# Projection bias added by GpSimd in the first stage, and ten filler products before the first transpose

### Which function is being tuned?

```python
xn = _layernorm(x)
x = x + gnn(xn, src, dst, w, W1, W2, W3) + mix(xn[None], Wq, Wkv, Wproj, bproj)[0]
x = x + ffn(_layernorm(x)[None], router_w, w1, b1, w2, b2)[0]

def mix(x, Wq, Wkv, Wproj, bproj):          # linear attention, 8 heads
    ...
    out = attn.transpose(0, 2, 1, 3).reshape(B, N, C)
    return jnp.einsum('bnc,oc->bno', out, Wproj) + bproj
```

### What does the change do?

The bias addition moves from GpSimd's loop of the aggregation into its loop of the first stage, three tiles behind `keep`, and its load is counted by the semaphore that GpSimd waits on at tile 2. TensorE runs ten products of zeros into a spare bank before the first transpose.

```diff
+BIAS_LAG = 3
...
-            sp.dma_start(bp[:], a["bp"]....to_broadcast([TP, D])).then_inc(mix_in, 16)
+            sp.dma_start(bp[:], a["bp"]....to_broadcast([TP, D])).then_inc(b2_in, 16)
...
+            def bias(t):
+                pool.wait_ge(xn_added, t + 1)
+                nc.gpsimd.tensor_tensor(xb[:, t, :], xb[:, t, :], bp[:], ALU.add).then_inc(bp_added, 1)
...
                 if t == 2:
-                    pool.wait_ge(b2_in, 16)
+                    pool.wait_ge(b2_in, 32)
...
+                if t >= BIAS_LAG:
+                    bias(t - BIAS_LAG)
                 if t % J == J - 1 and t // J >= 1:
                     split_z(t // J - 1)
+            for t in range(NT - BIAS_LAG, NT):
+                bias(t)
...
-                if t == 0:
-                    pool.wait_ge(mix_in, 32)
-                    pool.wait_ge(xn_added, NT)
-                nc.gpsimd.tensor_tensor(xb[:, t, :], xb[:, t, :], bp[:], ALU.add).then_inc(bp_added, 1)
...
             zero(ctx_ps[1], True)
+            keep_clock(m1, 10)
             transpose(0)
...
-                        pe.wait_ge(mix_in, 32)
+                        pe.wait_ge(mix_in, 16)
```

More of the change, by code:

```diff
@@ L424, in _ @@
             sp.dma_start(b2own[:], a["b2"].rearrange("e (q f) -> (e q) f", f=NX * D // P)).then_inc(b2_in, 16)
-            sp.dma_start(bp[:], a["bp"].rearrange("(a d) -> a d", a=1).to_broadcast([TP, D])).then_inc(mix_in, 16)
+            sp.dma_start(bp[:], a["bp"].rearrange("(a d) -> a d", a=1).to_broadcast([TP, D])).then_inc(b2_in, 16)
             sp.dma_start(wp, a["WpT"].rearrange("(k p) h -> p k h", p=P)).then_inc(mix_in, 16)
```

### Where does the old version spend its time?

How to read it: one execution, slowest core, us unless ns; L and a number is a source line. 1 busy time by engine, 2 the same in 40 slices (tenths; PEclk the granted TensorE clock), 3 DMA queues, 4 the chain that set the end, 5 groups by cost and what they waited for, 6 DMA issues and landing times.

```text
span 440.1 us, 9960 instructions
## 1 busy us (share of the span) xinstructions
PE 408.4 (93%) x3193; PEld 323.3 (73%) x3193; DVE 321.4 (73%) x878; ACT 265.2 (60%) x645; POOL 206.2 (47%) x242
## 2 busy tenths in 40 slices
PE   1989899997999999999999999788999999999985
PEld 0878687876777777777755657555999999899875
DVE  3587959958899999999727555666777776666662
ACT  1757565576787888888825614623777776444442
POOL 6054778258235554455400213572454454545454
PEclk9999999999999999999999988759999999999999
DMA  8938210007599999998996931124466556557660
GB/s 205 188 81 255 73 27 2 3 1 149 102 175 170 154 163 177 146 176 174 171 211 206 333 88 62 61 100 128 141 198 193 181 176 159 164 177 176 178 184 24
DMA packets 112258, 63.08 MB, mean 143 GB/s; under 512 B 88545, under 2 KB 102762, under 8 KB 112206
## 3 DMA queue, kind: packets, MB, share of 16 engines
q1 hardware_dynamic: 105022, 47.12, 50.8%
q0 software_dynamic: 6368, 14.47, 9.4%
q10 hardware_dynamic: 816, 0.85, 0.8%
HBM read 22.96 MB, written 21.44 MB: 101 GB/s over the span
## 4 chain that ended last, share of the span: by engine, by line
PE 60%; DVE 16%; issue 9%; DMA 7%; POOL 5%; ACT 2%; SPq 1%; DVEq 0%; POOLq 0%
PE bank L1665 10%; PE bank L1676 10%; PE bank L1416 5%; DVE region_a L975 5%; PE bank L1366 4%; PE bank L1428 4%; PE bank L1331 4%; PE bank L1459 4%; PE bank L1340 3%; PE bank L1654 3%; DMA region_a<-xs_next 2%; PE bank L1578 2%; PE bank L1347 2%; DMA out<-region_a 2%; PE bank L1564 1%
## 5 line engine op out<-in xcount | busy, mean ns | idle before, releaser
L720 ACT CAST region_a<-bank 128x500 bf16<-128x500 f32 (+1 forms) x119 | 72.4, 671 | 15.7 <-PE bank L1366 14.8
L1665 PE MATMUL bank<-region_a,region_c 128*128 128x128 f32 x496 | 65.7, 275 | 0.0
L1676 PE MATMUL bank<-region_c,region_a 128*128 128x256 f32 x248 | 63.7, 379 | 0.0
L1665 PEld LDWEIGHTS bank<-region_a,region_c 128*128 128x128 f32 x496 | 60.3, 191 | 0.3
L818 ACT ACTIVATE region_a<-bank,region_c 128x128 f32<-128x128 f32 x124 | 39.0, 366 | 32.5 <-PE bank L1665 32.5
L1127 DVE COPY region_c<-region_w 128x1026 f32 x62 | 43.2, 697 | 20.1 <-issue 18.6
L981 DVE TENSOR_TENSOR region_a<-iota,locs 128x3200 bf16<-128x3200 bf16 x25 | 54.5, 2182 | 0.0
L1366 PE MATMUL bank<-region_a 128*128 128x125 bf16 x625 | 53.0, 219 | 1.5 <-ACT region_a L720 1.4
L1366 PEld LDWEIGHTS bank<-region_a 128*128 128x128 bf16 x625 | 42.2, 101 | 13.5 <-ACT region_a L720 3.2
L655 POOL DMA_INDIRECT xs_next<-region_a x31 | 32.6, 1051 | 38.9 <-DVE region_a L1289 36.7
L642 POOL DMA_INDIRECT xs<-rows,slot_i x25 | 25.0, 999 | 53.9 <-ACT rows L764 38.3
(11 more groups left out here) (246 smaller groups left out, 789.9 us busy)
## 6 DMA issues: line engine op xcount, KB each, us to landing
region_a<-xs_next SPq DMA_DIRECT2D x31, 259.0 KB, 3.0
region_w<-in_w SPq DMA_DIRECT2D x4, 1024.0 KB, 9.8
region_a<-xs SPq DMA_DIRECT2D x31, 131.0 KB, 2.4
rows<-in_x SPq DMA_DIRECT2D x5, 560.0 KB
xs_next<-null SPq DMA_DIRECT2D x8, 259.0 KB, 4.3
xs_next<-null SPq DMA_DIRECT2D x1, 1554.0 KB, 10.9
xs<-null SPq DMA_DIRECT2D x8, 131.0 KB, 3.2
xs<-null SPq DMA_DIRECT2D x1, 786.0 KB, 7.5
```

The source lines that it names most:

```text
L720: nc.scalar.copy(to, count_bank(n)[:, 0:w * TP].rearrange("p (c t u) -> p c t u", c=w, t=NT)).then_inc(adj_done, 1)
L1665: last = nc.tensor.matmul(hid_ps[c % 2][:, f * P:(f + 1) * P], wc[:, c % 3, k * D + f * P:k * D + (f + 1) * P], xT[:, c % 2, k * P:(k + 1) ...
L1676: last = nc.tensor.matmul(y_ps[c % 2][:, 0:D], hT[:, c % 2, f * P:(f + 1) * P], wc[:, c % 3, (2 + f) * D:(3 + f) * D], start=False, stop=( ...
```

### What were the times without the change?

| what | before |
| --- | --- |
| median of 3 runs | 441.68 us |
| profiled execution: time, span | 441.83 us, 440.1 us |
| mean granted TensorE clock | 0.971 |
| busy over the span: TensorE, VectorE, ScalarE, GpSimd | 408.4, 321.4, 265.2, 206.2 us |
| busy, 165 to 190 us: TensorE, VectorE, DMA share | 24.38, 24.83 us of 25; 1.01 |
| GpSimd idle before its first gather of rows (38.57 us), and of windows (56.90 us) | 2.64 us, 3.48 us |
| a filler product of a later stage (128 x 512 bf16), median | 379 ns |

### What happened to the run time?

Change in run time: -1.0%.

The changed kernel took 437.1 us (median of five runs, 436.35 to 438.39) against 442.03 us for the kernel before on the same chip: a ratio of 0.9897 on record, 95% interval 0.9872 to 0.9922 (the two medians divided give 0.9888, inside it). In a second comparison, run later beside other kernels, the ratio was 0.9895 (0.9855 to 0.9934). The profiled execution spans 435.2 us against 440.1 us.

The account below looks back on a forecast made before the run. The prediction took the aggregation as paced by VectorE and TensorE nearly together (24.83 and 24.38 us busy of 25). Its terms, 1 + 2.3 = 3.3 us off, gave 438.7 us against 441.68, range 435.8 to 441.6.

Parts of the forecast that it names:

- Head start: Start of the kernel: ten fillers warm TensorE and the first tile gets back 1.5 to 2 us, less any overrun.
- Loss of half the head start at the gathers: Stage one: added GpSimd work keeps the gathered windows at the same clock time, so only about 1 us survives.
- Net of stage one: Stage one: about 1 us of the fillers' gain kept once GpSimd does the 25 additions there.
- Gain in the aggregation: Aggregation loop: without the additions VectorE gains up to 0.45 us a tile, TensorE then binds; some 2.3 us off.
- TensorE's floor: Aggregation: TensorE binds next, its 0.62 us idle in 25 us allowing 0.12 us a tile over 19 tiles.
- The way to the slower side: Gathers 2 us beyond slack, VectorE hit in stage one, transposing DMA keeps aggregation's pace: about 443 us; slower 0.07.

### Why it became 1% faster, and where the prediction was right and wrong

The main cause: in the aggregation GpSimd's 25 additions of the bias lengthened VectorE's one-hots (median 2256 ns against 1819 without them), and VectorE then set the length of a step, which is one of the 25 tiles; without the additions TensorE sets it, at a shorter one. The stretch from the handover (VectorE's first inversion of denominators, where stage one gives way to the aggregation) to the aggregation's end (TensorE's first product of the second graph layer) shrank from 128.3 to 123.5 us, which is 4.8 us of the 4.9 us by which the profiled span fell; what stage one lost (0.8 us) and the later stages gained (0.9 us) nearly cancel. With the additions left out entirely and nothing else changed, the kernel took 436.5 us against 441.6; with the same additions made into a scratch that nobody waits for, 442.0. The ten fillers bring about 2 us more (439.5 us alone), and the additions in their new place take about 3 us back, so that moving them without the fillers brought nothing clear of noise (440.8 us).

**How an addition and a one-hot collide.** Timelines of VectorE and of GpSimd of the kernel before, 140 to 152 us:

```profile
142.81 1.90 DVE L975 TENSOR_TENSOR region_a<-iota,keys 128x3150 bf16<-128x3150 bf16 x1
144.63 2.35 DVE L981 TENSOR_TENSOR region_a<-iota,locs 128x3200 bf16<-128x3200 bf16 x1
```

```profile
143.01 2.28 POOL L618 TENSOR_TENSOR rows<-rows,bp 125x256 f32<-125x256 f32 x1
```

The addition starts 0.2 us behind the key one-hot, and takes 2.28 us where its shortest took 0.64. It ends at 145.29, which is 0.66 us after the next one-hot's start. This reads as an addition that waited out the first one-hot and then ran for its own 0.64 us, in which the second one-hot waited. That one took 2.35 us; undisturbed it takes 1.82, as the changed kernel's median shows. By these durations both are held in turn rather than slowed together. The Trainium skill's page "SBUF — State Buffer", section "Who interferes with whom", says that a VectorE instruction with two inputs in SBUF contends with a GpSimd instruction that reads SBUF, and that one blocks the other; the trace agrees (0.5 us on the one-hot, 1.6 us on the addition).

**Head start, forecast at 1.5 to 2 us: right.** The second tile's products start 1.9 us earlier (13.59 us against 15.53). With the fillers alone the handover came 1.3 to 1.9 us earlier and the time fell by 2.1 us. The fillers ended with the idle time and not 1 us late.

**Loss of half the head start at the gathers: wrong cause.** The prediction let nine or ten additions ahead of the window gathers (the trace shows ten) use up the 3.48 us that GpSimd had idled just before them, so that the windows would land at the same moment. It left out the rest of GpSimd's idle time: before the change GpSimd waited 16.1 us in stage one for VectorE's normalizing operation, after it 3.6 us. The slack was enough. Waits of GpSimd in the changed kernel, 20 to 110 us (engine, line, waited for, us in total, times, longest):

```profile
POOL region_c L584 <- DVE row_i L915: 1.1, 1, 1.1
POOL region_w L591 <- DVE start_i L928: 0.7, 1, 0.7
```

GpSimd still waited for VectorE ahead of both gathers, and VectorE used the windows 1.4 us earlier than before (65.60 us against 67.02; with the fillers alone 64.83). The additions do most of their harm later, from 65 us on. Timeline of GpSimd in the changed kernel, 8 to 112 us:

```profile
81.19 2.53 POOL L560 TENSOR_SCALAR rows<-rows,rstd,shift 125x256 f32<-125x256 f32 x1 [0.26 <-DVE region_a L873]
83.69 0.76 POOL L565 TENSOR_TENSOR rows<-rows,bp 125x256 f32<-125x256 f32 x1
84.44 2.63 POOL L560 TENSOR_SCALAR rows<-rows,rstd,shift 125x256 f32<-125x256 f32 x1
87.03 0.67 POOL L565 TENSOR_TENSOR rows<-rows,bp 125x256 f32<-125x256 f32 x1
87.69 2.60 POOL L560 TENSOR_SCALAR rows<-rows,rstd,shift 125x256 f32<-125x256 f32 x1
90.26 0.76 POOL L565 TENSOR_TENSOR rows<-rows,bp 125x256 f32<-125x256 f32 x1
91.00 2.63 POOL L560 TENSOR_SCALAR rows<-rows,rstd,shift 125x256 f32<-125x256 f32 x1
```

VectorE's timeline over the same time:

```profile
88.24 1.79 DVE L980 TENSOR_TENSOR region_a<-iota,keys 128x3150 bf16<-128x3150 bf16 x1
89.94 0.49 DVE L873 TENSOR_SCALAR region_a<-rows,rstd,shift 125x256 f32<-125x256 f32 x1
90.35 0.94 DVE L885 SCALAR_TENSOR_TENSOR region_a<-region_a 125x256 f32<-125x256 f32 x1
```

Before, GpSimd made its kept rows in the gaps of VectorE, in 0.66 us. Now it is behind: each kept row falls on a one-hot and takes 2.6 us, and the addition that follows falls on VectorE's small operations, of which the one at 90.35 us takes 0.94 us where it otherwise takes 0.42. The late kept rows by themselves cost little. With two memsets in place of each addition GpSimd was late too and its kept rows took 2.4 to 2.5 us. The first of them, from the timeline of GpSimd in that run:

```profile
79.02 2.53 POOL L560 TENSOR_SCALAR rows<-rows,rstd,shift 125x256 f32<-125x256 f32 x1 [0.63 <-DVE region_a L874]
```

What differs is VectorE's three small operations of each tile (normalized rows, keys, queries). In stage one all 75 of them were busy 39.8 us in the changed kernel, 35.3 us with the memsets, 35.9 us with only the first nine additions there, and 34.6 us with the fillers alone. Three pieces of evidence carry this. With the additions in stage one and no fillers the handover was 3.2 us later than before. With the last sixteen additions taken out of stage one it was 2.1 to 3.2 us earlier than in the changed kernel. With all 25 replaced by memsets, with GpSimd busy 65.2 us in place of 68.6 from 20 to 100 us, it was 1.9 to 3.0 us earlier. The same section of the Trainium skill's page "SBUF — State Buffer" says that a GpSimd instruction that only writes does not contend with VectorE's two-input operations; the memsets agree with it (handover 102.0 us against 103.9 and 105.0).

**Net of stage one, forecast at 1 us gained: wrong in sign.** The handover came 0.8 us later (1.9 us in a second trace, in which the granted clock read 0.72 from 75 to 80 us and the first tile's slow 2.34 us for the projection's products came back): about 2 us won by the fillers, about 3 us lost to the additions. In its sum the prediction priced the additions in stage one only as queue time, though it priced them in the aggregation as interference.

**Gain in the aggregation, forecast at 2.3 us: right mechanism, half the size.** The aggregation became 4.1 to 4.8 us shorter. The mis-sized term is TensorE's floor. The prediction took 0.62 us of TensorE idle in 25 us as all that could be won, 0.12 us a step over 19 steps. The chain of waits, one line each time the same product comes round, gives the true steps. Before:

```profile
150.22 0.47 PE bank L1366 x8
...
160.18 0.47 PE bank L1366 x8
...
170.12 0.47 PE bank L1366 x8
```

After:

```profile
155.15 0.47 PE bank L1371 x8
...
159.83 0.47 PE bank L1371 x8
...
164.50 0.47 PE bank L1371 x8
...
169.19 0.47 PE bank L1371 x8
```

Before, two steps lie between the lines, so a step is 4.98 us; after, it is 4.68. The gain is 0.30 us a step here, from 0.12 expected. Over the whole loop it is less even: by the starts of VectorE's inversions a step fell from 5.01 to 4.84 us in the first seven full steps, from 4.98 to 4.68 in the next eight and from 4.99 to 4.67 in the last five. That is 5.1 us over twenty steps, 0.26 a step; 0.4 us went back at the loop's two ends. Why the gain grows along the loop was not tried. The windows table shows why the idle time misled: columns are us, TensorE, weight loads, VectorE, ScalarE and GpSimd busy, TensorE clock, DMA share, GB/s. Before, 165 to 190 us:

```profile
165.00:190.00 25.00, 24.38 (x264) 18.14 (x265) 24.83 (x31) 21.22 (x36) 13.07 (x11) 1.00 1.01 171
```

After:

```profile
165.00:190.00 25.00, 25.00 (x277) 18.78 (x277) 23.73 (x35) 21.13 (x37) 2.28 (x6) 1.00 1.08 179
```

In 5.02 steps TensorE was busy 24.38 us, 4.86 a step; afterwards it did the same step in 4.68. So 0.18 us a step that counted as busy was not needed. The ends of products are modelled in the profile and may cover short waits; that this is the reason was not shown. From 118 to 147 us the reading is plainer still: the kernel before shows TensorE busy 29.00 us of 29, and yet its step fell by 0.17 us. With additions over half the columns VectorE was busy 24.73 us of 25 in this stretch and the aggregation already had 4.0 us of its gain, with TensorE busy for the whole 25 us, so nearly all of the gain is there once the one-hot is 0.23 us shorter.

**The way to the slower side happened in one part of three.** It needed late gathers, additions that hit VectorE's own work in stage one, and a DMA that keeps the aggregation's pace. The second came, at about 3 us. The gathers were not late. The DMA share rose to 1.08 and the steps became shorter all the same, so a share of 1.01 had been no limit.

**The total of 438.7 us came out close to the measured 437.1 in part by luck, because two errors cancel:** stage one was put 1.8 to 2.9 us too well, the aggregation 1.8 to 2.5 us too badly, and 0.9 us of the profiled lead lies in the later stages. Those stages run the same instructions in every version and took 204.9 to 210.5 us; the granted clock there was 0.95 in the two shortest and 0.93 in the three longest, and what moves it was not tried.

### What carries over to other kernels?

Price an instruction that GpSimd makes beside a busy VectorE by what it does to VectorE and to its own neighbours, in the new place as in the old one: here one addition cost a one-hot 0.5 us in one stage, and sixteen of the same additions cost the handover 2 to 3 us in another. Where an engine's busy share is near 100%, take its step from the distance between two passes of one instruction in a stretch where nothing else binds, not from its idle time. Fillers that end as the first real product starts are cheap: ten of them brought 2 us of 441 with one line.

### What did the hardware show that was not expected?

The granted clock reads 1.00 over the first 30 us of the kernel before, yet after 4.19 us without work the first tile's products took 2.34 us for what takes 1.24 us one tile later. With fillers ahead they take 1.24 us from the first. Ten fillers took 4.47, 3.92 and 3.85 us in three traces of that same start, against 0.379 us each in a later stage. In one of these traces, the second of the changed kernel, the same products took 2.34 us again at 77 us, after a wait of 1.34 us, and there the granted clock does show it: 0.72 from 75 to 80 us. In the other trace the same wait of 1.34 us was followed by 1.24 us at 1.00, so the wait alone does not decide it. At the kernel's start the rate is thus read from the products' durations; the granted clock does not show it.
